# Moving the transposed tokens' buffer by 64 bytes in an attention and FFN kernel

### What does this kernel compute?

```python
x = x + attn_ref(layernorm(x), w_qkv, w_o)        # 16 heads of 128
x = x + xattn_ref(layernorm(x), memory, mask)     # 64 memory rows
x = x + ffn_ref(layernorm(x), W, bias, rw1, ...)  # 512x512, 16 experts of rank 16, top 2
# attention of one head, as the reference has it
scores = einsum('bhqd,bhkd->bhqk', q, k) / sqrt(128)
probs = softmax(scores, axis=-1)
values = einsum('bhqk,bhkd->bhqd', probs, v)
```

### What does the change do?

Two small buffers that were declared behind `xT`, `ident` and `ones` are declared ahead of them. They take 64 bytes of each partition, so `xT`, `ident` and `ones` start 64 bytes later. `w_raw`, `w_sp` and all that is declared behind them stay where they were. No instruction is added, removed or reordered.

```diff
         x_rows = sb("x_rows", [P, NT, D])
         norm_buf = sb("norm_buf", [P, NT, D])
+        warm = sb("warm", [P, 1])
+        touched = sb("touched", [P, 2, 2])
         xT = sb("xT", [P, 2, NK, SQ], f32r)
         ident = sb("ident", [P, P])
         ones = sb("ones", [P, P], f32r)
-        warm = sb("warm", [P, 1])
-        touched = sb("touched", [P, 2, 2])
```

### What does the profiler show before the change?

The page is one execution under the profiler, slowest core; times in us unless marked ns, Lnnn a source line. Parts: engine busy times, 40 slices in busy tenths (PEclk is TensorE's granted clock), DMA queues, the critical chain, the costliest instruction groups (busy, mean ns, idle before and its releaser), DMA issues.

```text
span 226.3 us, 4345 instructions; the slowest of 8 cores (224.9 to 226.3 us)
## 1 busy us (share of the span) xinstructions
PE 217.7 (96%) x1114; PEld 180.5 (80%) x1114; DVE 143.8 (64%) x324; ACT 121.4 (54%) x275; POOL 137.5 (61%) x146
## 2 busy tenths in 40 slices
PE   7599999999999999999999999999999999999995
PEld 6479888888886888888888888888888888675884
DVE  2574875565698695748474747474747477468572
ACT  2345767474617765657565757474757454245210
POOL 2336486767576788797978787878787824010500
PEclk9999999999999999999999999999999999999999
DMA  5944408594908060605050505060501010000002
GB/s 125 280 151 142 142 0 129 166 236 155 261 17 257 22 183 5 185 0 190 1 187 0 188 0 187 0 191 0 185 0 49 0 49 0 0 0 3 1 4 93
DMA packets 7609, 21.42 MB, mean 95 GB/s; under 512 B 1632, under 2 KB 2016, under 8 KB 7456
## 3 DMA queue, kind: packets, MB, share of 16 engines
q1 hardware_dynamic: 7296, 21.13, 31.7%
q10 hardware_dynamic: 288, 0.00, 0.1%
HBM read 20.61 MB, written 0.52 MB: 93 GB/s over the span
## 4 chain that ended last, share of the span: by engine, by line
PE 86%; DVE 5%; DMA 3%; issue 2%; ACT 2%; SPq 0%; POOL 0%; DVEq 0%; ACTq 0%; POOLq 0%
PE score_ps L467 18%; PE k_ps L439 6%; PE k_ps L438 6%; PE k_ps L440 6%; PE q_ps L440 6%; PE q_ps L439 6%; PE q_ps L438 6%; PE out_ps L439 3%; PE out_ps L438 3%; PE out_ps L440 3%; DMA w_raw<-in_w_first 3%; PE vc_ps L438 3%; PE vc_ps L440 3%; PE vc_ps L439 3%; PE k_ps L461 1%
## 5 line engine op out<-in xcount | busy, mean ns | idle before, releaser
L362 POOL TENSOR_TENSOR w_sp<-w_raw,w_sp 128x512 fp32r<-128x512 f32 x47 | 62.4, 1333 | 9.2 <-ACT w_sp L718 7.2
L895 DVE TENSOR_REDUCE negm<-score_ps 128x1 f32<-128x512 f32 x63 | 42.9, 690 | 35.4 <-PE score_ps L467 34.9
L752 ACT ACTIVATE E<-score_ps,negm 128x512 f32<-128x512 f32 x63 | 43.2, 690 | 28.4 <-DVE negm L895 28.2
L467 PE MATMUL score_ps<-qk 128*128 128x512 f32 x189 | 48.6, 392 | 0.5 <-ACT E L752 0.5
L467 PEld LDWEIGHTS score_ps<-qk 128*128 128x128 f32 x189 | 34.2, 188 | 7.9 <-issue 1.5
L718 ACT ACTIVATE w_sp<-w_raw 128x512 fp32r<-128x512 f32 x48 | 30.1, 626 | 5.7 <-DMA w_raw<-in_w_first 5.7
L914 DVE SCALAR_TENSOR_TENSOR acc<-E,rz,acc 128x256 f32<-128x256 f32 x45 | 26.6, 592 | 8.2 <-DVE rz L902 8.2
L359 POOL TENSOR_TENSOR acc_sp<-acc,ones 128x256 fp32r<-128x256 f32 x15 | 9.2, 613 | 28.1 <-DVE acc L914 28.1
L439 PE MATMUL q_ps<-xT,w_sp 128*128 128x512 f32 x60 | 23.7, 395 | 0.0
L440 PE MATMUL q_ps<-xT,w_sp 128*128 128x512 f32 x60 | 23.7, 395 | 0.0
L438 PE MATMUL k_ps<-xT,w_sp 128*128 128x512 f32 x60 | 23.6, 394 | 0.0
(11 more groups left out here) (212 smaller groups left out, 422.9 us busy)
## 6 DMA issues: line engine op xcount, KB each, us to landing
w_raw<-in_wqkv SPq DMA_DIRECT2D x15, 768.0 KB, 5.9
wo_raw<-in_wo SPq DMA_DIRECT2D x16, 256.0 KB, 3.7
x_rows<-in_x SPq DMA_DIRECT2D x4, 256.0 KB, 5.0
W_raw<-in_WT SPq DMA_DIRECT2D x1, 1024.0 KB, 8.1
w_raw<-in_w_first SPq DMA_DIRECT2D x3, 256.0 KB, 7.3
xaw_raw<-in_xaw SPq DMA_DIRECT2D x1, 640.0 KB, 6.7
BT_raw<-in_BT SPq DMA_DIRECT2D x1, 512.0 KB, 6.0
bias_b<-in_bias SPq DMA_DIRECT2D x1, 256.0 KB, 4.8
```

What stands on the lines that cost most here:

```text
L362: return nc.gpsimd.tensor_tensor(dst, src, hi.bitcast(fp32), ALU.subtract)
L467: return nc.tensor.matmul(score_bank(h, t)[:, :], qk[:, h % 2, 0, fq, t * P:(t + 1) * P], qk[:, h % 2, 1, fk, :], start=start, stop=stop)
L752: nc.scalar.activation(E[:, h % 2, t], score_bank(h, t)[:, :], ACT.Exp, bias=negm[:, h % 2, t:t + 1], accum_out=zsum[:, h % 2, t:t + 1])\
L895: nc.vector.tensor_reduce(negm[:, h % 2, t:t + 1], score_bank(h, t)[:, :], AX.X, ALU.max, negate=True).then_inc(max_ready, 1)
```

### How long did it take before?

| what | value |
|---|---|
| median of 3 executions (lowest, highest) | 227.16 us (227.07, 227.46) |
| profiled execution, span of its slowest core | 226.3 us |
| its eight cores | 224.9 to 226.3 us |
| granted TensorE clock | 1.000 of full speed (0.998 on cores 0 and 6) |
| busy: PE, PEld, POOL, DVE, ACT | 96%, 80%, 61%, 64%, 54% |
| share of the chain that ended last: PE | 86% |

### Faster or slower?

Change in run time: -0.41%.

The kernel takes 226.22 us (median of 20 executions, 225.83 to 228.12) where the kernel before takes 227.27 us (20 executions beside them). The ratio, taken from the executions in the chip's fast state only, is 0.9959, with a 95% interval of 0.9945 to 0.9974: 0.9 us less, between 0.6 and 1.2 us, where the two medians differ by 1.05 us. The forecast was faster, but by 2.6 us.

What follows compares the result with a forecast made beforehand. TensorE was taken to bound the sixteen heads; queries and keys 2.1 us, values 0 to 1.0, head 0 up to 0.3, together 2.1 to 3.4, less a little for waits, about 2.6 us: 224.6 us, within 223.5 to 227.3.

Steps and rivals of the forecast that it cites:

- a weight load and the moving reads disturb each other less: Assumed reason, in TensorE's matmuls, why equal address remainders of the two operands give shorter distances; 6 ns a projection matmul.
- That TensorE bounds the heads, and that a changed distance goes straight into the time: In the sixteen heads matmuls follow without a gap, score tiles waiting 0.5 us in all, so time follows start-to-start distance.
- That 6 ns could be read from a group that already had equal remainders: Six score matmuls at equal remainders start 227 ns apart, twelve query projections at unequal ones 233 ns.
- Its second reading: Matmul durations elsewhere: `mem_sp` against `eT_sp`, equal remainders, 390 ns; `W_sp` against `xT`, unequal, 395 ns.
- That each of the 360 query and key matmuls gains these 6 ns, 2.1 us in all: Query and key projections get equal remainders; 6 ns each over 360 matmuls gives 2.1 us.
- That nothing else moves, and the values gain between nothing and 6 ns: Score, output, column-sum and `W_sp` pairs keep their relation; 180 value matmuls of 256 columns give 0 to 1.0 us.
- longer waits of the score tiles: A little subtracted for score tiles finding their bank not yet free, as happened once for 0.5 us.
- That the 48 matmuls of head 0 give up to 0.3 us: The 48 matmuls of head 0 were to add up to 0.3 us of gain.
- The strongest way to the other side: Score order makes the 6 ns; `xT` off a 256-byte boundary costs 540 projections a ns or two: 227.9 us; slower 0.07.

### Why was the prediction right in direction and wrong in size?

The kernel before took 227.27 us and the kernel after 226.22 us; the forecast was 224.6 us.

**The main cause.** A buffer's remainder is that of its start address divided by 256 bytes. With equal remainders of the stationary operand (`w_sp`) and the moving one (`xT`), a matmul of 512 columns starts 227 ns after the one before it; with remainders 64 bytes apart it starts 233 ns after it. The keys show it alone: twelve in 2.79 us before and 2.73 after. The stretch from the first score matmul to the last, in which the sixteen heads are worked through, fell from 170.97 to 169.52 us. With the tokens' buffer alone moved it took 169.47 us. With only `ident` and `ones` moved it took 171.05 us. With `xT` at its old address, and the weights and all behind them moved by 64 bytes instead, it took 169.5 us. With `val_sp` alone moved onto the remainder of `wo_sp`, the output projection went from 233.5 to 226.7 ns. Why equal remainders are faster is not shown: that a weight load and the moving reads disturb each other less, as the prediction took it, was not separated from other reasons.

**That TensorE bounds the heads, and that a changed distance goes straight into the time.** Right. One score tile waited for another engine, 0.5 us before and 0.3 us after, and the stretch shrank on all eight cores by the same 1.45 us.

**That 6 ns could be read from a group that already had equal remainders.** Right for the size: the scores' 227 ns against the queries' 233 came true for the keys, and in the run with `val_sp` moved for the output projection. The prediction wrote the remainders as 64 and 0; as built they are 192 and 128, with the same distance of 64. It had chosen one of two score groups, though. The score tiles behind the queries use the same buffer, and in the same trace they took 127.37 - 125.99 = 1.38 us for six, 230 ns each. So a group's pace already depended on what ran ahead of it, and not on its own operands alone. Its second reading, 390 ns of duration for `mem_sp` and `eT_sp` against 395, shows little: it is one matmul, the other three groups of that pair had means of 390, 393 and 443 ns, and a duration is not a distance.

**That each of the 360 query and key matmuls gains these 6 ns, 2.1 us in all.** This is the step that failed. The 180 keys gained it: their distances sum to 1.08 us less over the stretch. The 180 queries gained 0.52 us, about half. Behind the column sums, which have 256 columns, the first seven of twelve query matmuls stand 228 to 242 ns apart and only the last five 227. Both together gave 1.6 us.

**That nothing else moves, and the values gain between nothing and 6 ns.** Wrong, in both directions, and this is the second step that failed. By the distances summed over the stretch, as the mean of the cores, the score tiles behind the queries gained 0.50 us; 0.2 of it is the shorter wait. Before, the first three of them stood 237, 232 and 231 ns apart and the rest 227; after, all stand at 227. They most likely no longer suffer from a slow group ahead. But the score tiles behind the values lost 0.33 us, the values, which the prediction put at up to 1.0 us of gain, lost 0.19, the output projection lost 0.13 and the column sums 0.02. With 0.03 us of gain at the two ends this makes the 1.45 us: 1.08 + 0.52 + 0.50 + 0.03 - 0.33 - 0.19 - 0.13 - 0.02. The prediction had also subtracted for longer waits of the score tiles; there were none.

**That the 48 matmuls of head 0 give up to 0.3 us.** They gave nothing. These matmuls of 256 columns stand ahead of the stretch. Where none of them waited, they mostly stood 118 ns apart before and 120 ns after; by an estimate from these two they lost 0.1 us.

**From the stretch to the device time.** The heads became 1.45 us shorter in the traced executions, and the parts ahead of them and behind them stayed within 0.2 us on the mean of the cores. The device time over 20 executions fell by 0.9 us (0.6 to 1.2). The traced execution of the kernel after is the fastest of its 20 (225.83 us). The mean span of a core was 224.11 us over all 20, and 225.26 us over 19 later executions of the kernel before: 1.15 us less, where the two traced executions are 1.5 us apart. Which part of the kernel takes the difference in the other executions is not on record.

**The strongest way to the other side**, that the 6 ns come from the order of the score products and that an `xT` off a boundary of 256 bytes costs something, is ruled out twice: the run with `xT` at its old address and moved weights had the full gain with the order unchanged, and `xT` had not lain on such a boundary before either.

**Why 512-column groups start slowly behind 256-column ones after the change** is open. It is not that the value weights' remainder spoils the pace: with these weights 64 bytes off, the values went back to 117.8 ns and the score tiles behind them stayed at 231. It is not inherited from the output projection either: with that pair made equal too, its matmuls fell to 227 ns and the score tiles stayed at 231. With every pair equal, both groups behind 256 columns still start slowly, the queries with 233, 236, 228, 232 and 231 ns. Before the change the score tiles behind the values started at 227 ns; there `xT`, which the last value matmul streams while the first score weights load, lay 64 bytes off `qk`, and in all the slow cases it lay level with `qk`. That fits the score tiles of every run but was not tested by itself. It does not cover the queries: with the change the last moving operand of the column sums lay 160 bytes off `w_sp`, and the queries started slowly all the same, with 242 and 230 ns.

The Trainium skill ("TensorE: Matmul & The Clock Gate", section "Back-to-back issue gap") gives about 131 ns a matmul for a stream of weight loads and matmuls of 512 columns, and the distance of isolated warm matmuls as N/2.4 + 2.5 ns, 216 ns for 512 columns. The granted clock was 0.998 to 1.000 in both profiles, the 2.4 GHz level, and no group of 512 columns here reaches either figure: the best of these streams of a weight load and a matmul stand at 227 ns, the unequal ones at 233. The measurement decides for this kernel.

### What carries over to other kernels?

Where TensorE streams without gaps and every matmul has its own weight load, compare the start-to-start distances of groups of one form; if they differ by a few ns, look at the remainders of the two operands' addresses, and try a pad of some bytes. Count the gain group by group and with its neighbours, since a group's distance also depends on what runs ahead of it: here the forecast was 2.6 us, the heads gave 1.45 us and the device time 0.9 us. Small effects like this one are read from the starts in the trace, where eight cores agreed to 0.06 us, and not from the device time, whose interval was 0.6 us wide.

### What did the runs show of the hardware?

- The distance between float32 matmuls, each with a weight load of its own, depends on how the addresses of the stationary and the moving operand lie to each other. Behind another group of 512 columns it was 226.7 ns at equal remainders of 256 (`xT` and `w_sp` both at 192, or both at 128; `val_sp` and `wo_sp` both at 192), 232.9 ns with 64 bytes between `xT` and `w_sp`, 231.9 to 233.5 ns with 160 bytes between `val_sp` and `wo_sp`. Whether 256 is the period, and not a smaller one, was not tried.
- For value matmuls of 256 columns it is the other way round: 117.8 ns with 64 bytes between the operands, 118.6 to 119.4 ns at equal remainders. The column sums, also 256 columns, were fastest at equal remainders (116.2 against 119.8 to 121.0 ns).
- A change of address in one pair changes the pace of its neighbours: with the change the output projection, whose own addresses did not change, went from 231.9 to 233.5 ns, and the score tiles behind the queries from 230.0 to 226.7. With the output projection's pair made equal, the values behind it went from 118.6 to 119.4 ns.
